# A mixture-of-experts transformer layer on one core: the last of every four expert weight copies moved from VectorE to a transfer of SyncE

**Trace summary.** One profiled execution on the slowest core, in us unless ns is written; L12 is line 12 of the kernel. 1 busy time (PEld: TensorE's weight loads), 2 busy tenths in 40 slices (PEclk: granted clock), 3 DMA queues, 4 the chain that ended last, 5 costly groups with the idle time before them and its releaser, 6 DMA issues. The chain is left out here.

```text
span 3294.2 us, 66251 instructions
## 1 busy us (share of the span) xinstructions
PE 2608.8 (79%) x23180; PEld 1282.0 (39%) x23180; DVE 2413.4 (73%) x5824; ACT 1893.8 (57%) x3062; POOL 1500.0 (46%) x1463
## 2 busy tenths in 40 slices
PE   6899997789999777689999886768999977757700
PEld 3222234432223457542223356633222345646600
DVE  6799976579997547588998466777989764667734
ACT  4467784436777537644778645653677853656700
POOL 1244345312333367202555466511455546718866
PEclk9689998869999889867999898986999989989955
DMA  2323344100110339701222228921223233979953
GB/s 64 129 104 130 126 159 170 55 9 37 43 53 30 149 108 328 228 27 20 40 40 40 43 119 292 304 94 33 33 37 43 34 148 116 322 245 273 285 146 119
DMA packets 241547, 393.02 MB, mean 119 GB/s; under 512 B 20928, under 2 KB 207168, under 8 KB 238144
## 3 DMA queue, kind: packets, MB, share of 16 engines
q1 hardware_dynamic: 173056, 262.91, 23.7%
q0 software_dynamic: 68160, 125.88, 15.3%
HBM read 200.49 MB, written 187.70 MB: 118 GB/s over the span
## 5 line engine op out<-in xcount | busy, mean ns | idle before, releaser
L779 DVE TENSOR_REDUCE mxp<-mx 128x1 f32<-128x512 f32 (+3 forms) x2304 | 1371.7, 654 | 249.5 <-PE mx L582 149.8
L684 ACT ACTIVATE pt<-sc 128x1024 f32<-128x1024 f32 (+3 forms) x1280 | 1095.2, 896 | 534.5 <-PE sc L604 525.2
L578 PE MATMUL mx<-ks,qs 48*128 48x512 f16 (+3 forms) x2560 | 827.7, 383 | 57.3 <-DVE mxp L779 29.0
L604 PE MATMUL sc<-qs,ks 50*128 50x512 f16 (+3 forms) x2560 | 605.5, 364 | 53.5 <-ACT pt L684 36.0
L755 POOL TENSOR_SCALAR_AFFINE_SELECT pt<-pt 128x512 f32<-128x512 f32 x256 | 162.9, 636 | 1060.8 <-ACT pt L684 1060.3
L619 PE MATMUL pv<-pt,vs 128*32 128x512 f32 (+3 forms) x5120 | 639.8, 573 | 4.6 <-POOL pt L755 2.5
L578 PEld LDWEIGHTS mx<-ks,qs 48*128 48x128 f16 x2560 | 212.0, 96 | 701.6 <-DVE mxp L779 632.4
L1313 POOL DMA_INDIRECT x_slots<-x_row,slot x288 | 300.3, 1043 | 119.7 <-issue 108.7
L1343 DVE COPY wt<-w_all 128x1024 f16 x512 | 217.1, 434 | 183.4 <-issue 136.2
L740 POOL DMA_INDIRECT acc<-y_slots,slot x192 | 297.2, 1548 | 54.7 <-issue 51.8
L1245 PE MATMUL px<-id,attn 128*128 128x128 f16 x2048 | 145.1, 227 | 199.9 <-DVE xt L1359 103.4
(11 more groups left out here) (168 smaller groups left out, 3481.5 us busy)
## 6 DMA issues: line engine op xcount, KB each, us to landing
attn<-x_slots SPq DMA_DIRECT2D x128, 576.0 KB, 6.0
y_slots<-ys SPq DMA_DIRECT2D x128, 512.0 KB
x_slots<-empty SPq DMA_DIRECT2D x64, 576.0 KB, 4.9
w_all<-w_dram SPq DMA_DIRECT2D x16, 2304.0 KB, 19.8
w_dram<-w_out POOLq DMA_DIRECT2D x12, 768.0 KB, 3.9
xs<-xt SPq DMA_DIRECT2D x16, 512.0 KB, 4.1
xin<-x SPq DMA_DIRECT2D x16, 512.0 KB, 6.1
acc_dram<-x SPq DMA_DIRECT2D x4, 2048.0 KB, 6.2
```

The source lines that it names most:

```text
L578: mm = nc.tensor.matmul(mx[at % NMX][:, i * w:(i + 1) * w], qs[lo:lo + M_ROW, q0:q0 + P], ks[lo:lo + M_ROW, kcol(c) + c0:kcol(c) + c0 + w] ...
L604: mm = nc.tensor.matmul(sc[at % NSC][:, par, 0:CH - r], ks[lo:lo + M_ROW + 2, kcol(c) + j * P:kcol(c) + (j + 1) * P], qs[lo:lo + M_ROW + 2 ...
L684: nc.scalar.activation(pt[k % NP][:, 2 * pair:2 * pair + 2, r:CH], sc[at % NSC][:, :, 0:CH - r], ACT.Exp, scale=DH ** -0.5).then_inc(s_ex, 1)
L779: nc.vector.reduce_max(mxp[c % 2][:, piece, col:col + 2 * len(heads) - 1:2], mx[at % NMX][:, 0:len(heads) * w].rearrange("p (h w) -> p h w ...
```

**Old kernel.**

| | before |
|---|---|
| median of 3 runs | 3296.02 us |
| profiled execution, its own time | 3296.3 us |
| span of its profile | 3294.2 us |
| TensorE busy | 2608.8 us (79%) |
| VectorE busy | 2413.4 us (73%) |
| ScalarE busy | 1893.8 us (57%) |
| the 512 copies `wt<-w_all` on VectorE | 217.1 us, 434 ns each |

**Reference program.**

```python
topk_idx, topk_w = _router(x, gate_w, e_bias)
combine = jnp.zeros((T, N_EXPERTS)).at[jnp.arange(T)[:, None], topk_idx].add(topk_w)
h = _relu2(jnp.einsum('th,eih->tei', x, up_w))
h = h * combine[:, :, None]
moe_out = jnp.einsum('tei,ehi->th', h, down_w)
```

**Patch.** In each group of four tiles VectorE copies the weights of the first three. Those of the fourth are copied from `w_all` to the same `wt` buffer by a DMA that SyncE issues. SyncE reads the expert's number into a register of its own, waits until the buffer is free, and issues the transfer behind the load of the token rows of the group after. Four semaphores count its landings, and TensorE waits for them ahead of the fourth tile. VectorE still reads the expert's number of every tile, since the scales need it.

```diff
+                def weights(g):
+                    n = g * TPC + TPC - 1
+                    expert = sp.value_load(tile_e[0:1, n:n + 1], min_val=0, max_val=NE - 1)
+                    if n >= NW:
+                        sp.wait_ge(s_dn, (n - NW) // TPC + 1)
+                    sp.dma_start(wt[n % NW][:, :], w_all[:, bass.ds(expert, 1), :].rearrange("p o c -> p (o c)")).then_inc(s_wd[g % (NW // TPC)], 16)
+
                 for g in range(GROUPS + BEHIND):
                     if g < GROUPS:
                         if g >= NXG:
                             sp.wait_ge(s_tr, g - NXG + 1)
                             sp.wait_ge(s_wc, TPC * (g - NXG + 1))
                         sp.dma_start(xg[:, g % NXG, :, :], x_slots[b % 2][g * CH:(g + 1) * CH, :].rearrange("(t p) c -> p t c", p=P)).then_inc(s_x[g % NXG], 16)
+                    if g < NW // TPC:
+                        weights(g)
+                    elif NW // TPC < g <= GROUPS:
+                        weights(g - 1)
                     if g >= BEHIND:
...
-                            pe.wait_ge(s_wt, g * TPC + t + 1)
+                            if t < TPC - 1:
+                                pe.wait_ge(s_wt, g * (TPC - 1) + t + 1)
+                            else:
+                                pe.wait_ge(s_wd[g % (NW // TPC)], 16 * (g * TPC // NW + 1))
...
                 def weights(n):
                     expert[n] = dve.value_load(tile_e[0:1, n:n + 1], min_val=0, max_val=NE - 1)
+                    if n % TPC == TPC - 1:
+                        return
                     if n >= NW:
```

More of the change, by code:

```diff
@@ L1203, in routed @@
         o = [[pb(f"o{n}{k}", [P, 2 * D], f32, ph) for k in range(2)] for n in range(2)]
-        (s_tr, s_xd, s_xa, s_wt, s_wc, s_z, s_r, s_hi, s_lo, s_dn, s_ye, s_x0, s_x1, s_x2, s_y0, s_y1, s_y2) = S = sems(
+        (s_tr, s_xd, s_xa, s_wt, s_wc, s_z, s_r, s_hi, s_lo, s_dn, s_ye, s_x0, s_x1, s_x2, s_y0, s_y1, s_y2, *s_wd) = S = sems(
             ph, "e_tr", "e_xd", "e_xa", "e_wt", "e_wc", "e_z", "e_r", "e_hi", "e_lo", "e_dn", "e_ye",
-            "e_x0", "e_x1", "e_x2", "e_y0", "e_y1", "e_y2")
+            "e_x0", "e_x1", "e_x2", "e_y0", "e_y1", "e_y2", "e_w0", "e_w1", "e_w2", "e_w3")
         s_x, s_y = [s_x0, s_x1, s_x2], [s_y0, s_y1, s_y2]
```

**Estimate beforehand.** VectorE was taken to pace the first stage and DMAs the last, with DMA engines full in both. +35 us (last stage) and +6 (first three), with an unpriced TensorE wait against cheaper packets, were put at +34: 3330 us, range 3280 to 3385.

**After the run.** The kernel now needs 1.3% more time.

| | before | after |
|---|---|---|
| median, runs of both on one chip | 3289.58 us | 3331.91 us (3324.06 to 3339.5, 4 runs) |
| ratio to before | | 1.0126 (95%: 1.0104 to 1.0147) |
| span of the profiled execution | 3294.2 us | 3330.3 us |
| VectorE busy | 2413.4 us | 2373.8 us |
| SyncE's DMA queue, bytes in the span | 262.91 MB | 296.47 MB |

What follows compares the result with a forecast made beforehand.

Steps and rivals of the forecast that it cites:

- The last stage is bound by the DMA engines: Last stage: ScalarE and TensorE wait for DMAs; the DMA engines are full at a share of 1.14, taken for the ceiling.
- The price of a packet: Each group's 128 new packets of 2048 bytes: about 100 ns each, scaled by bytes from 53 ns, or 0.8 us a group.
- the forecast's sum: Last stage: packet time of all engines over SyncE's remaining share, 3.4 / 0.71 = 4.8 us a group to 4.2 / 0.71 = 5.9.
- +1.1 us x 32 = +35 us: Last stage: each of 32 groups goes from 4.8 to 5.9 us on full DMA engines, +35 us.
- Net +2 us a stage, +6 in all: First three stages: +0.25 us for some 22 groups beside the sends, about 0.5 us saved in some 8 after them.
- TensorE may wait for it: Fourth tile's weights: the transfer starts a little over one group ahead of use, behind a token load; no size given.
- The other side: DMA engines take packets without delay, first three stages' groups shrink 0.5 us, last unchanged: -48 us, 3248 us; over 0.5% faster 0.18.
- The sum of +34 us: Whole kernel: last stage's +35, first three's +6, a possible TensorE wait, against perhaps cheaper 2 KB packets; 3330 us.

Runs made afterwards that it cites:

- the saving alone: Against the kernel before: VectorE copies three weights of four, no transfer on SyncE, fourth tile multiplied with the third's weights; 3277.22 us, ratio 0.9968.

**Why the time came out near the forecast, though two steps of it were wrong.**

The kernel got slower by 1.26% (about 42 us) because the weights of every fourth tile, 256 KB a group, went onto DMA engines that were already full wherever GpSimd's own DMAs ran beside them (a share of 0.92 to 1.14), and because SyncE's wait for a free buffer set those bytes ahead of the next token load. With VectorE's fourth copy taken out and no transfer at all (the fourth tile then uses the third's weights), the kernel took 0.9968 of the time before. With the 256 KB transfers added to that, but no wait for a free buffer and none of TensorE for their landing, it took 1.0057; with SyncE's wait for the down product as well, 1.0109; the change itself took 1.0126. The change with its waits but 2 KB instead of 256 KB in each transfer took 0.9954. So the bytes are the main cause, about 29 us (35 us by the medians), and the wait adds some 17 us that it costs only together with them. Less the 10 us of the saving that is 36 us; the last 0.17% up to the change is within the intervals.

Where the time went agrees. In the first three routed stages the loss lies in the first 22 steps of a loop, mostly beside GpSimd's sends of rows (337.0 to 356.9 us in sum); in the nine steps after that, where the engines had room (a share of 0.39 to 0.82), nothing was lost (123.9 and 123.0 us). Adding the bytes to the kernel without a transfer lengthened the loops of the first three stages by 24.6 us in sum and the last stage, from its start to the closing part, by 7.0 us (204.2 to 211.2).

Point by point:

- **The last stage is bound by the DMA engines (right).** The forecast took a DMA share of 1.14 for the ceiling, 0.71 of it for SyncE's queue. After the change the share is 1.14 again, the queue's 68.6% against 65.9%. The bytes, without waits, took the loop to 172.4 us, from 144.2 us with the copy gone and no transfer.
- **The price of a packet (mis-sized).** The forecast had 100 ns for each new packet of 2048 bytes. Of 27109 packets in 68.6% x 135 x 16 us, 24 x 128 = 3072 are new; at 53 ns for the 24037 others, about 70 ns are left for each, an estimate that takes the price of the others as unchanged. With that the forecast's sum gives (3.4 + 0.6) / 0.71 = 5.6 us a group; the loop of 175.0 us over 31 steps is 5.65 us, where 5.9 was forecast and 4.80 was the time before.
- **"+1.1 us x 32 = +35 us" from the last stage (wrong step).** The loop grew by 26 us, but only 8.7 us reached the end. The forecast took the loop for the end of the stage. Before the change, the loop was done 19 us ahead of GpSimd's adds: ScalarE's `n_sd` waited 19.1 us for `n_eps`, which GpSimd writes behind them. That wait stands in the profile before, and the forecast left it out.
- **"Net +2 us a stage, +6 in all" for the first three (wrong step).** They added 22 us (10.0, 6.7 and 5.6). The forecast had two terms for a stage: +0.25 us for each of 22 groups beside GpSimd's sends, and -0.5 us for each of 8 groups behind them. The second failed by most: it should have given 12 us in all, and the last nine steps gave 0.9 us. With the fourth copy gone and no transfer, they gave no more than 0.15 us a step. The first came near, +0.30 us a step, but not by the forecast's mechanism. It had the sends at 0.34 of the DMA engines; the trace has 28.1% from 1290 to 1340 us. With that and its ceiling of 1.14 the sum gives 4.2 / 0.86 = 4.9 us, below the 5.04 us of VectorE, and so no loss. What failed is the ceiling: the share rose only to 1.03, SyncE's queue from 72.0% to 72.5%. With 0.725 and the 4.0 us of all engines from above, the sum gives 5.5 us; measured were 5.4 us a step in the first 22. The forecast also had no price for what SyncE does in order: the loops of the three took 433.3 us in sum with the copy gone and no transfer, 457.9 us with the bytes added, and 482.5 us with SyncE's wait too.
- **"TensorE may wait for it" (named without a price; not borne out).** With the bytes and TensorE's wait for their landing, but without SyncE's wait, the kernel took 1.0055, against 1.0057 without either. The late issue that the forecast saw did cost, but through SyncE: what stood behind the wait was held back.
- **The other side, -48 us if the DMA engines take the packets without delay.** Even with no packets at all it was a gain of 0.3%. The loops of the first three stages got 27.6 us shorter, and the two profiled executions differ by 22.8 us, but these are one execution each: the ratio over all runs stands for 10 us, the medians for 13.5 us.

The sum of +34 us came near the +42 us measured by luck: a term four times too large (35 for 8.7 us in these two executions) met one almost four times too small (6 for 22 us). A further 4.9 us of the difference between the two profiled executions lies ahead of all changed code.

The Trainium skill, "DMA: Bandwidth & Descriptors", section "Issuing engines are not separate DMA queues", says that DMAs share the same 16 DMA engines whichever engine starts them. This case agrees: with SyncE's new transfers the first three stages took 19.9 us more in the steps mostly beside GpSimd's sends and nothing more behind them.

What stays open: in the first stage VectorE's idle time without a releaser in the profile went from 34.2 us with the copy gone to 42.9 us with the bytes added. Which wait that is, or whether the address registers are filled later, no run tells. It doesn't follow the DMA share alone: ahead of the copies of the kernel before it was 17.7 us in 80 us at a share of 1.00 and 17.0 us in 80 us at 1.14. TensorE's clock has a part that isn't parted from the rest either. The transposes, up and down products took 528.3 us in sum before and 548.9 us after, at the lower granted clock told of below. The clock was lower where TensorE idled more, but slower matmuls may lengthen the groups in turn. And that SyncE's wait costs through the order of bytes and load is read from its timeline; no run kept the bytes and the wait and put the load first.

**What to carry to other kernels.**

Before work is moved from an engine to a DMA, look at the DMA share of that very stretch. At a share of about 1.0 the transfers within SBUF had a price here, even where an engine and not a DMA ended most waits; at 0.4 to 0.8 they had none. On an in-order queue, ask which loads become ready while a transfer waits for its buffer: the wait was free by itself and cost once its bytes stood in front of such a load. A buffer that comes free earlier, or a load that goes first, is what to try; neither was measured. And ask what ends a stage, not only what paces its loop: 26 us of a slower loop became 9 us of time, and the time saved in the last loop became none.

**What the runs showed of the hardware that was not expected.**

- At a share of the DMA engines of about 1.0 there was still room in bytes: 341 GB/s with the saving alone, 366 GB/s with the weight transfers, at shares of 1.02 and 1.03. By the estimate above, the packets of 2048 bytes within SBUF took about 70 ns each in the last stage, against 53 ns for packets of 1067 bytes on average.
- VectorE's copies kept their length (434 ns before, 440 ns after) while the idle time around them grew. The Trainium skill, "SBUF — State Buffer", section "SBUF: two separate sides", says that a compute operation cannot be slowed by a DMA, the ports being separate. The 440 ns agree for the operation itself; VectorE's idle time without a releaser grew with the bytes all the same, from 34.2 to 42.9 us in the first stage.
- TensorE's granted clock was lower where it idled more: in 3020 to 3100 us it was 1.00 before, with 60.8 us busy, and 0.91 after, with 58.5 us busy for fewer matmuls (732 against 848). In the group whose up products start at 1303.12 us, right behind 2.30 us of idle time ahead of the transposes, it was 0.50, which is 1.2 of 2.4 GHz, and the 24 matmuls took 2.77 us, where those from 1305.69 us of the kernel before, behind 1.68 us of idle time, took 1.50 us. What that gave to the total was not measured on its own.
